# Value projections earlier, mean-free feed-forward weights, and another order of the work around the last heads

**Trace summary.** One profiled execution on the slowest core, in us unless ns is written; L12 is line 12 of the kernel. 1 busy time (PEld: TensorE's weight loads), 2 busy tenths in 40 slices (PEclk: granted clock), 3 DMA queues, 4 the chain that ended last, 5 costly groups with the idle time before them and its releaser, 6 DMA issues.

```text
span 315.0 us, 6054 instructions
## 1 busy us (share of the span) xinstructions
PE 304.2 (97%) x1860; PEld 273.3 (87%) x1860; DVE 245.9 (78%) x847; ACT 214.5 (68%) x683; POOL 163.8 (52%) x164
## 2 busy tenths in 40 slices
PE   7989999999999999999999999999999999989992
PEld 6679888999998998898999998899899988989881
DVE  3798887878988888777778898878877897681673
ACT  3558777776778886776766656777665657677362
POOL 2646668686474656667674543434444550440223
PEclk9999999999999999999999999999999999999997
DMA  7552131242070212121010100011111100000001
GB/s 254 171 135 68 34 102 67 102 116 91 3 261 6 69 35 69 33 69 33 35 35 33 35 33 21 15 34 35 33 34 35 35 2 0 1 2 0 33 36 67
DMA packets 9807, 17.92 MB, mean 57 GB/s; under 512 B 1200, under 2 KB 2480, under 8 KB 9648
## 3 DMA queue, kind: packets, MB, share of 16 engines
q1 hardware_dynamic: 9632, 17.28, 17.4%
q10 hardware_dynamic: 144, 0.26, 0.2%
HBM read 16.49 MB, written 1.05 MB: 56 GB/s over the span
## 4 chain that ended last, share of the span: by engine, by line
PE 55%; DVE 5%; ACT 5%; issue 3%; POOL 2%; POOLq 0%; ACTq 0%; DVEq 0%
PE bank_y L302 9%; PE bank_q L302 7%; PE bank_v L302 7%; PE bank_k L302 7%; PE bank_o L414 4%; PE bank_s L384 4%; PE bank_o L416 3%; PE bank_s L382 3%; ACT probs L953 2%; PE bank_v L481 1%; PE bank_o L399 1%; PE bank_o L400 1%; PE bank_v L511 1%; DVE rope L673 1%; DVE rope L675 1%
## 5 line engine op out<-in xcount | busy, mean ns | idle before, releaser
L1171 POOL TENSOR_TENSOR qk_lo<-stage,qk_hi 128x512 fp32r<-128x512 f32 x32 | 41.3, 1289 | 114.0 <-ACT qk_hi L917 114.0
L953 ACT ACTIVATE probs<-masked,nmin 128x128 f32<-128x128 f32 x128 | 50.4, 395 | 62.5 <-issue 30.4
L686 DVE CUSTOM_DVE_ANT_0 masked<-bank_s,mask 64x128 f32<-64x128 f32 (+1 forms) x192 | 50.3, 287 | 1.4
L1187 POOL TENSOR_TENSOR qr<-rope 128x512 f32<-128x512 f32 x32 | 41.4, 1294 | 4.7 <-DVE rope L675 4.7
L1187 POOL TENSOR_TENSOR kr<-rope 128x512 f32<-128x512 f32 x32 | 41.4, 1295 | 3.2 <-DVE rope L675 3.2
L963 ACT ACTIVATE probs<-probs,rinv 128x128 f32<-128x128 f32 x128 | 40.8, 390 | 1.7 <-DVE rinv L707 1.2
L302 PE MATMUL bank_y<-o_hi,head_hi 128*128 128x256 f32 x128 | 36.7, 287 | 0.1
L302 PE MATMUL bank_y<-o_hi,head_lo 128*128 128x256 f32 x128 | 36.2, 283 | 0.0
L302 PE MATMUL bank_y<-o_lo,head_hi 128*128 128x256 f32 x128 | 36.1, 282 | 0.0
L302 PE MATMUL bank_v<-v_hi,x_hi 128*128 128x512 f32 (+1 forms) x80 | 31.9, 398 | 0.0
L384 PE MATMUL bank_s<-kr,qr 128*128 128x192 f32 x128 | 31.4, 327 | 0.0
(11 more groups left out here) (202 smaller groups left out, 864.5 us busy)
## 6 DMA issues: line engine op xcount, KB each, us to landing
stage<-w_qk_dram SPq DMA_DIRECT2D x31, 256.0 KB, 2.8
stage<-w_v_dram SPq DMA_DIRECT2D x8, 256.0 KB, 2.8
stage<-w_o_dram SPq DMA_DIRECT2D x8, 256.0 KB, 3.8
acc<-x_nat_dram SPq DMA_DIRECT2D x1, 1024.0 KB, 7.1
rope<-x_T_dram SPq DMA_DIRECT2D x2, 256.0 KB, 4.1
acc<-ctx_T_dram SPq DMA_DIRECT2D x1, 512.0 KB, 5.1
acc<-x_T_dram SPq DMA_DIRECT2D x1, 512.0 KB, 4.8
out_dram<-acc SPq DMA_DIRECT2D x2, 256.0 KB, 2.5
```

Source lines behind the costliest of these rows:

```text
L686: return dve.tensor_tensor_reduce(cols(masked[rows, b, o:o + S0]), scored, cols(mask[rows, o:o + S0]), -SCALE, 3e38, ALU.add, ALU.min, nmi ...
L953: last = act.activation(probs[:, u % 2, b, o], masked[:, b, o], ACT.Exp, bias=nmin[:, b, c:c + 1], scale=-1.0, accum_out=rsum[:, 2 * b + c ...
L1171: pool.tensor_tensor(qk_part(qk_lo, u), staged(u % 2), qk_part(qk_hi, u).bitcast(F32), ALU.subtract).then_inc(lo_done[u % 2], 1)
L1187: pool.tensor_tensor(dst[:, u % 2, :], rope[:, n, :], rope[:, n + 1, :], ALU.add).then_inc(rotated, 1)
```

**Timings so far.**

| | before |
|---|---|
| time, median of 3 runs | 316.98 us (316.94 to 317.01) |
| the profiled execution's own time | 317.03 us |
| its span | 315.0 us |
| TensorE matmul busy | 304.2 us, 97% |
| VectorE busy | 245.9 us, 78% |
| ScalarE busy | 214.5 us, 68% |
| GpSimd busy | 163.8 us, 52% |
| granted TensorE clock | 0.995 |

**Reference program.**

```python
x = _layernorm(x + _L0_attn_ref(x, L0_attn_w_qkv, L0_attn_w_o), axis=-1)
x = _layernorm(x + _L0_xattn_ref(x, ctx_1024, L0_xattn_Wq, L0_xattn_bq, L0_xattn_Wk, L0_xattn_bk), axis=-1)
x = _layernorm(x + _L0_ffn_ref(x, L0_ffn_weight, L0_ffn_gate_w, L0_ffn_A_w, L0_ffn_B_w), axis=-1)
# attention: q, k, v = x @ w_qkv.T; rope; softmax over a window of 64; y = heads @ w_o.T
# cross: softmax((c @ Wq.T + bq) @ (c @ Wk.T + bk).T), x_m = x @ attention
# feed-forward: out = x @ weight.T; t = (x @ A_w) * (top-2 gate weights); out + 16 * t @ B_w
```

**Patch.** Values 0 and 1 are projected in period 0, values 2 and 3 in period 1, and value p + 2 in period p after that; values 1 and 3 go into the two banks of the output sums, and values 4 to 7 are kept in the buffer that later holds the mixing matrices. The third piece of value weights is loaded earlier, and value weights are split ahead of query and key weights. The feed-forward and low-rank weights get the mean over their outputs subtracted, so that the shift of the last norm is gone. The low-rank transposes and the feed-forward of B1 move up among the last heads. The last output projection is cut in two halves with the transposes of T4 and T5 between them. Gate comparisons of two tiles are one instruction. The exponentials of T67 move ahead of the low-rank copies of T4 and T5, and ScalarE's queue issues the store of T6. Declarations of buffers and semaphores are left out here.

```diff
         def pair_vals(u):
-            return vals[:, :].rearrange("p (a b m n) -> p a b m n", a=2, b=2, m=2)[:, u // 2 % 2, u % 2, :, :]
+            place = vals[:, :] if u < 4 else mix_T[:, :, :, :].rearrange("p b k n -> p (b k n)")
+            return place.rearrange("p (a b m n) -> p a b m n", a=2, b=2, m=2)[:, u // 2 % 2, u % 2, :, :]
         def values_of(p):
-            return p if p < 7 else p + 1 if p == 7 else p + 2
-
-        def more_values(p):
-
-            return {6: 7, 7: 9}.get(p)
+            return [2 * p, 2 * p + 1] if p < 2 else [p + 2] if p < UNITS - 2 else []
...
+        bank_vals = {1: bank_y[0], 3: bank_y[1]}
...
         bank_a = {0: bank_v, 2: bank_v, 4: bank_q, 5: bank_s[0], 6: bank_o, 7: bank_s[1]}
-        bank_b = {0: bank_v, 2: bank_q, 4: bank_y[0], 5: bank_v, 6: bank_y[1], 7: bank_k}
+        bank_b = {0: bank_v, 2: bank_v, 4: bank_y[0], 5: bank_v, 6: bank_y[1], 7: bank_k}
...
         ln_rstd = [sem(f"ln_rstd{i}") for i in range(3)]
-        ln_shift = sem("ln_shift")
+        weight_sums, weight_mean, weight_centred = sem("weight_sums"), sem("weight_mean"), sem("weight_centred")
...
             sp.dma_start(x_second, x_T[:, :, PAIR:2 * PAIR]).then_inc(xT2_in, 16)
+            load_v(2)
...
             for part, done, count in ((B0, x3_done_act, 2), (B1, x3_done_act, 4), (T4, x3_done_act, 5),
-                                      (T5, x3_done_act, 6), (T6, x3_done_act, 7), (T7, x3_done, 1)):
+                                      (T5, x3_done_act, 6), (T7, x3_done, 1)):
...
                     pe.wait_ge(x2lo_done, 1)
-                wait(pe, v_copied, n)
+                if n in bank_vals:
+                    pe.wait_ge(xproj_copied, 2)
+                else:
+                    wait(pe, v_copied, n)
...
-                g, b, pair = group(u), u % 2, u // 2 % 2
+                g, b = group(u), u % 2
                 if loads_vo(u):
                     pe.wait_ge(lo_done[WO], g + 1)
-                pe.wait_ge(head_done, 2 * (u // 2) + 2)
                 if u == b and b < 2:
-                    pe.wait_ge(xproj_copied, 2)
+                    pe.wait_ge(v_copied, 4)
                 if u == HALF + b:
                     pe.wait_ge(x1_summed, 2 * b + 2)
                 for m in range(2):
-                    c = b * SEQ + m * P
-                    for j in range(2):
-                        slot = 2 * pair + j
-                        rhs = [o_part(w, g)[:, j * DM:(j + 1) * DM] for w in (o_hi, o_lo)]
-                        mm = three_passes(bank_y[b][:, m * DM:(m + 1) * DM],
-                                          (head_hi[:, slot, c:c + P], head_lo[:, slot, c:c + P]), rhs,
-                                          g == 0 and m == 0 and j == 0, g == GROUPS - 1 and m == 1 and j == 1,
-                                          skip_group_check=True)
+                    mm = out_project_half(u, m)
                 mm.then_inc(y_ready, 1)
+
+            def out_project_half(u, m):
+                g, b, pair = group(u), u % 2, u // 2 % 2
+                pe.wait_ge(head_done, 2 * (u // 2) + 2)
+                c = b * SEQ + m * P
+                for j in range(2):
+                    slot = 2 * pair + j
+                    rhs = [o_part(w, g)[:, j * DM:(j + 1) * DM] for w in (o_hi, o_lo)]
+                    mm = three_passes(bank_y[b][:, m * DM:(m + 1) * DM],
+                                      (head_hi[:, slot, c:c + P], head_lo[:, slot, c:c + P]), rhs,
+                                      g == 0 and m == 0 and j == 0, g == GROUPS - 1 and m == 1 and j == 1,
+                                      skip_group_check=True)
+                return mm
...
                 if part == B0:
-                    pe.wait_ge(own_added, 2)
+                    pe.wait_ge(ffn_in, 48)
...
                 i = part[0]
+                if part == B0:
+                    pe.wait_ge(weight_centred, KT + 1)
...
-                pe.wait_ge(v_copied, values_of(p) + 1)
-                if more_values(p):
-                    v_project(more_values(p))
+                if p < UNITS - 2:
+                    pe.wait_ge(v_copied, values_of(p)[0] + 1)
...
             transposes(UNITS - 3)
+            pe.wait_ge(v_copied, UNITS)
+            lora_transposes(B1)
             out_project(UNITS - 6)
+            out_project(UNITS - 5)
             scores(UNITS - 1)
             attend(UNITS - 3)
-            out_project(UNITS - 5)
             transposes(UNITS - 2)
-            out_project(UNITS - 4)
+            feed_forward(B1)
             attend(UNITS - 2)
             transposes(UNITS - 1)
-            pe.wait_ge(v_copied, UNITS)
-            lora_transposes(B1)
+            out_project(UNITS - 4)
             out_project(UNITS - 3)
             attend(UNITS - 1)
-            feed_forward(B1)
             out_project(UNITS - 2)
-            out_project(UNITS - 1)
-
-            pe.wait_ge(x3_summed, end(B1))
+            out_project_half(UNITS - 1, 0)
             x1_transposes(T4)
             pe.wait_ge(masked_done, 2 * UNITS)
             x1_transposes(T5)
+            out_project_half(UNITS - 1, 1).then_inc(y_ready, 1)
+
+            cross_mix(T4)
             pe.wait_ge(head_done, UNITS)
             x1_transposes(T6)
-            cross_mix(T4)
             x1_transposes(T7)
-            pe.wait_ge(v_copied, UNITS)
+            pe.wait_ge(x3_summed, end(B1))
...
             dense(T5, 0)
-            dense(T6, 0)
             lora_transposes(T4)
             lora_transposes(T5)
+            dense(T6, 0)
...
                 dve.wait_ge(ln_rstd[2], end(part))
-                dve.tensor_scalar(acc[:, i, :], summed, moments[:, 2, i, 0:1], rstd[:, 2, i:i + 1],
-                                  ALU.subtract, ALU.mult).then_inc(done, 1)
+                dve.tensor_scalar(acc[:, i, :], summed, rstd[:, 2, i:i + 1], None, ALU.mult).then_inc(done, 1)
+
+            def sum_weights():
+                dve.wait_ge(own_added, KT)
+                dve.tensor_reduce(fsum[:, 0:KT], ffn_w[:, :, 0:DM], AX.X, ALU.add).then_inc(weight_sums, 1)
+                dve.tensor_reduce(fsum[:, KT:KT + 1], lora_b[:, :], AX.X, ALU.add).then_inc(weight_sums, 1)
...
                 dve.tensor_tensor(ebias[:, i:z], nlmax[:, i:z], rstd[:, 1, i:z], ALU.mult).then_inc(lmax_done, n)
-                for t in range(i, z):
-                    other = logit[:, t - i, :].unsqueeze(1).to_broadcast([P, e8, e8])
-                    mine = logit[:, t - i, :].unsqueeze(2).to_broadcast([P, e8, e8])
-                    larger, equal = before[:, t, :, 0, :], before[:, t, :, 1, :]
-                    compared = counted_gate(dve.tensor_tensor(equal, other, mine, ALU.is_equal))
-                    dve.tensor_tensor(larger, other, mine, ALU.is_gt)
-                for t in range(i, z):
-                    equal = before[:, t, :, 1, :]
-                    if t == i:
-                        dve.wait_ge(gate_step, compared)
-                    made = counted_gate(dve.tensor_tensor(
-                        equal, equal, tri[:, :].rearrange("p (e f) -> p e f", f=e8), ALU.mult))
+                other = logit.unsqueeze(2).to_broadcast([P, n, e8, e8])
+                mine = logit.unsqueeze(3).to_broadcast([P, n, e8, e8])
+                larger, equal = before[:, i:z, :, 0, :], before[:, i:z, :, 1, :]
+                compared = counted_gate(dve.tensor_tensor(equal, other, mine, ALU.is_equal))
+                dve.tensor_tensor(larger, other, mine, ALU.is_gt)
+                first = tri[:, :].rearrange("p (e f) -> p e f", f=e8).unsqueeze(1).to_broadcast([P, n, e8, e8])
+                dve.wait_ge(gate_step, compared)
+                made = counted_gate(dve.tensor_tensor(equal, equal, first, ALU.mult))
...
                 if p == 18:
+                    sum_weights()
...
             head_low(UNITS - 2)
+            ln3_sums(B1)
             head_low(UNITS - 1)
-            add_attention(T4)
-            add_attention(T5)
-            ln3_sums(B1)
-            add_attention(T6)
-            add_attention(T7)
-            ln1_sums(T4)
-            ln1_sums(T5)
-            ln1_sums(T6)
-            ln1_sums(T7)
+            for part in (T4, T5, T6, T7):
+                add_attention(part)
+            for part in (T4, T5, T6, T7):
+                ln1_sums(part)
...
                     dst = pair_vals(n).rearrange("p m n -> p (m n)")
-                    wait(act, o_ready, 2 * (n // 2) - 2)
                 else:
                     dst = four_vals(n)[:, n % 4, :]
                     act.wait_ge(o_ready, n // 4 * 4 - 4)
-                act.activation(dst, bank_v[:, :], ACT.Copy).then_inc(v_copied, 1)
+                act.activation(dst, bank_vals.get(n, bank_v)[:, :], ACT.Copy).then_inc(v_copied, 1)
...
                 act.wait_ge(mix_ready, b + 1)
+                if b == 0:
+                    act.wait_ge(o_ready, 8)
...
             def norm_apply(part, summed, done):
```

(78 more changed lines are left out.)

**Outcome.** Change in run time: +0.37%.

| | before | after |
|---|---|---|
| time, median (6 runs each) | 317.0 us | 318.28 us (318.18 to 318.37) |
| ratio after / before | | 1.0037, 95% interval 1.0025 to 1.005 |
| span of the profiled execution | 315.0 us | 316.5 us |
| TensorE busy | 304.2 us | 306.0 us |
| GpSimd busy | 163.8 us | 165.2 us |

A forecast was written before the change was run, and what follows sets the result against it. TensorE was taken to bound the kernel, busy 304.2 of 315.0 us. Terms -0.8 + 0.5 - 0.7 - 0.8 - 0.8 - 0.2 gave -2.8 us, stated as 2.5 us: 314.5 us, range 313.3 to 316.2 us.

The forecast's parts named there:

- A second value projection fills the 0.92 us wait at the start: At the start, TensorE's 0.92 us wait for a weight piece's low part gets covered by work due later; 0.8 us gained.
- The weight sums should hide under TensorE: Mid-kernel: weight sums added to VectorE and GpSimd should hide under TensorE; no term in the sum.
- Net loss 0.5 us among the last heads: Last heads: without B1's feed-forward TensorE waits about 1.5 us, the 0.77 us wait gets filled; net loss 0.5 us.
- The filling of the 0.77 us wait ahead of the last scores: Among the last heads: an output projection and transposes fill TensorE's 0.77 us wait before the last scores.
- The tail: Kernel's end: gains from transposes 0.7, earlier selection 0.8, removed shifts 0.8 and split stores 0.2 us.
- transposes 0.7: Last projection: transposes inside it cover the 0.31 us wait for T6's sums and the work start behind them; about 0.7 us.
- selection 0.8: Tail: merged gate comparisons and earlier exponentials of T67 let the selection start about 0.8 us sooner.
- shift 0.8: Tail: without the shifts, 0.50 us between inverse deviations and 0.27 us before the last scaling, some 0.8 us goes.
- store 0.2 us: Kernel's end: two stores issued by two engines save 0.2 us.
- The other side: First periods wait 2 us or more, unfilled wait after last attention takes the tail's gain: 318.0 us; slower given 0.05.

**Why the prediction was wrong.**

The prediction was 314.5 us, 2.5 us faster; measured were 318.28 us, 1.3 us slower. It had the places of the gains right. What failed are two mid-kernel terms: the earlier value projections were put down as a gain of 0.8 us and cost 0.6 to 0.9 us, and the weight sums were put at nothing and cost 0.8 to 0.9 us. The tail's terms were also too large, and the loss among the last heads too small.

**The main cause.** Three losses of the change add up to more than the rest of it wins. Compared with the old order of the value projections the new one costs 0.63 us by the traces (with the old one put back alone the kernel took 317.35 instead of 318.28 us). The weight sums in period 18 cost 0.76 us by the traces (moved to period 22 alone: 317.35 us). The wait behind the last attention costs 1.4 us (filled by putting the last attention ahead of an output projection, alone: 316.88 us). With all three undone the kernel took 315.43 us, 1.64 us under the kernel before, and that is what the rest of the change is worth. Along the trace, the changed kernel is 1.59 us late at the scores of period 30, loses 0.88 us more among the last heads and wins 0.97 us in the tail: 1.5 us of span.

**"A second value projection fills the 0.92 us wait at the start: -0.8 us."** (The wait is for the low part of a weight piece.) This step failed. The fill is real and larger: by period 1 the kernel is 1.19 us ahead for its work. But the work was taken out of periods 6 and 7, which had two value projections each. There TensorE began to wait for the other engines: counted with its work, the kernel was 1.86 us ahead at period 6, 0.22 at period 8, and 0.90 us behind at period 13. Two of the waits can be named. In period 6 the projection of values 8 waits for a split that GpSimd starts at 64.62, because these values are now wanted one period earlier than before and their weights are not. In periods 7, 8, 10 and 12 the attention waits for ScalarE's copy of the new values, which stands behind the exponentials and the copy of the probabilities. With that wait dropped where it isn't needed the kernel took 317.56 us, and by period 13 it was exactly where the old value schedule put it: 109.89 us behind the first scores in both, against 110.51 in the changed kernel and 109.64 before. So this wait is what the new schedule costs against the old one. It is not why the early lead itself is lost: without the wait the kernel is 0.87 us ahead of the kernel before at period 8 and 0.25 us behind at period 13. That the other engines are too slow there for the shorter periods is argued from this, not shown by a run of its own. The prediction looked at the period that receives the work and not at those that lose it.

**"The weight sums should hide under TensorE."** This step, the weight sums put at nothing, failed too, and it was a sentence without a sum. The two reductions are 0.65 and 0.41 us on VectorE, in a period where it also adds the attention (0.69 us), right before periods that have norms. VectorE's reciprocal of period 18 is 0.90 us later than before, as everything is; that of period 19 is at 182.27 instead of 180.47, 1.80 us later, and TensorE lost 0.68 us by period 21. GpSimd's part, the subtraction of the means, starts only at 187.32, when VectorE was already late, and VectorE's next reciprocal is no later for it (191.58 instead of 189.77); no run moved it alone. Four periods later the same work cost nothing. A VectorE share of 78% over the span doesn't say where its slack lies.

The Trainium skill, page Perfetto Trace Analysis, section Optimization Strategy, says that the most-contended engine can change over time within a kernel. In these traces the busiest engine stays the same, TensorE, with 35.40 of 35.40 us between the scores of periods 18 and 22 (with the sums moved) and 9.90 of 10 us between 280 and 290 us in the kernel after. What changes is the engine next behind it: VectorE with 30.55 of 35.40 us in the first stretch, ScalarE with 8.83 of 10 us in the second, where VectorE has 5.54.

**"Net loss 0.5 us among the last heads."** The feed-forward of B1 moved away from behind the last attention, where it had covered the making of the head's parts. The mechanism was right, the size was off. The wait was put at 1.5 us and was 1.41. The filling of the 0.77 us wait ahead of the last scores was counted as a gain of nearly 0.8 us and a little more; the whole stretch from the scores of period 30 to the output projection of unit 30 grew by 0.88 us. That the hole costs its full length is shown by the last attention put ahead of an output projection: 1.40 us less.

**The tail.** About 2.5 us was forecast in four terms (transposes 0.7, selection 0.8, shift 0.8, store 0.2 us), and the stretch from the output projection of unit 30 to the end fell by 0.97 us. Term by term:

- The transposes inside the last projection gave 0.39 us instead of 0.7: to the cross product of T5 it takes 4.91 us instead of 5.30.
- The selection of the experts starts 0.70 us sooner, counted from the same projection, close to the 0.8 that were forecast. But only part of that gain reached the end. Before, TensorE stood still ahead of the transposes of T6 until the selection was done, 0.54 us by its weight loads. Now VectorE ends its products for T6 and T7 at 309.01 us, and TensorE reaches the transposes at 309.18, behind 2.6 us of feed-forward and low-rank products without a wait. So its own work in order sets their start. They come 0.32 us sooner than before, counted from the same projection.
- The shift was worth 0.74 us from the last low-rank product to the end of the last scaling (3.75 us before, 3.01 after), as forecast at 0.8.
- The store on ScalarE's queue gave nothing. From the end of the last scaling to the end of the span it takes 3.1 us, before 3.0.

**The other side** that the prediction named, at 318.0 us, had two halves. The first was that early value weights delay the other weights and TensorE waits 2 us or more in the first periods; this did not happen, no wait of over 0.4 us is new there. The second was that the unfilled wait after the last attention takes what the tail gives; this did happen, 1.4 against 0.97 us. That the time came out so close to it, at 318.3 us, is luck: the mid-kernel losses stand where it had the first.

**What to carry to other kernels.**

Work that is moved into a wait leaves a hole or a shorter stretch where it came from. Before the gain is counted, look how much slack the other engines have there once that work is gone, and whether an instruction waits for something that it doesn't use: one such wait was worth 0.6 us here. Compare the start of the same instruction in both traces, stage by stage, corrected for the work done so far and for a different start of the trace; the busy share of a saturated engine hides what is lost. A small addition to a nearly full engine belongs in a stretch where that engine has room, and an independent block of work belongs right behind the matmul whose result the other engines have to process before TensorE can go on: a swap of two calls was worth 1.4 us here.

**What the runs showed of the hardware.**

With the feed-forward of B1 put back behind the last attention alone, the kernel took 320.57 us, and TensorE had a hole of 2.69 us with little work around it (1.02 us busy of 3 us). Some 1.3 us behind the hole's end the granted clock fell to 0.50, the lower of the two levels, and stayed there from 288 to 291 us, and the output projections there took 4.12 instead of 2.95 us. So the hole cost more than its own length: 1.5 us came on top. The hole of 1.41 us behind the last attention of the changed kernel was followed by matmuls at 0.12 us from start to start and a granted clock of 1.00 from 294 to 298 us.

The Trainium skill, page TensorE: Matmul & The Clock Gate, section What's actually happening, says that the array's clock is gated to half its pulses after idle time and released by activity. The 0.50 of this run agrees.
